# Packing the 100 image tokens of a group: 612 token columns in halves of 306 instead of 640 in halves of 320

### What is the reference?

```python
h = concat([conv(x_img) + pos, quantised_table[x_txt]], axis=1)       # 25 + 128 tokens a sample
q, k, v = (layernorm(h) @ W.T + b for W, b in ((Wq, bq), (Wk, bk), (Wv, bv)))
h = h + softmax(q @ k.T / sqrt(16) + chebyshev_bias) @ v              # 12 heads of 16
y = layernorm(h)
shared = (silu(y @ shared_gate) * (y @ shared_up)) @ shared_down      # 192 -> 384 -> 192
p = sigmoid(y @ router_w + routing_bias); w = top2_of_3(p), normalised to sum 1
routed = sum_e w[e] * ((silu(y @ gate[e]) * (y @ up[e])) @ down[e])
out = h + shared + routed
```

### Which lines change?

The image rows of the four samples stand without gaps, as rows 0 to 99 of the fifth tile. The token axis of the transposed activations and of the hidden units shrinks from 640 to 612, and a half from 320 to 306. The query, key and value stacks of the attention keep their 160 columns a sample, so the score products are as before. What reads or writes the fifth tile takes 100 rows or columns instead of 128, and the image part of the output is stored by one transfer instead of four. Two fills are new at the start, of the rest of a logits tile and of rows 96 to 127 of the fifth token tile.

```diff
--- before.py
+++ after.py
@@ -30,7 +30,9 @@
 EC = E * CH
-HALF = COLS // 2
+TOK = NB * S
+HALF = TOK // 2
+IMGS = NB * IMG
 NORD = 6
@@ -84,14 +86,14 @@
         token_ids = sb("token_ids", [P, NB], I32)
-        patches = sb("patches", [P, KCONV, P])
+        patches = sb("patches", [P, KCONV, IMGS])
         tok = sb("tok", [P, T, D])
         h1 = sb("h1", [P, T, D])
         h2 = sb("h2", [P, T, D])
 
         xn = [sb(f"xn{i}", [P, T, 2 * P]) for i in (1, 2)]
         ctx_n = sb("ctx_n", [P, D])
-        v_all = ctx_n[:]
+        v_all = ctx_n[0:IMGS]
 
@@ -101,8 +103,8 @@
 
-        x1t = sb("x1t", [P, 3, COLS], F32R)
-        x2t = sb("x2t", [P, 3, COLS], F32R)
+        x1t = sb("x1t", [P, 3, TOK], F32R)
+        x2t = sb("x2t", [P, 3, TOK], F32R)
         qk_parts = sb("qk_parts", [P, QKC, 3, COLS], BF16)
@@ -114,11 +116,11 @@
 
-        hid = sb("hid", [P, EC, COLS])
+        hid = sb("hid", [P, EC, TOK])
         flat = hid[:].rearrange("p e c -> p (e c)")
         prob_t = [flat[:, i * 4 * S:(i + 1) * 4 * S].rearrange("p (h c) -> p h c", h=4) for i in range(2)]
         prob_i = [flat[:, (8 + i) * S:(9 + i) * S] for i in range(2)]
-        CT0 = EC // 2 * COLS - NB * QUADS * P
+        CT0 = EC // 2 * TOK - NB * QUADS * P
         ctxt = flat[:, CT0:CT0 + NB * QUADS * P].rearrange("p (b t c) -> p b t c", b=NB, t=QUADS)
@@ -166,7 +168,7 @@
         gu_done, (silu_done, hid_done) = count("gu_done", 4 * EC), (count(n, 2 * EC) for n in ("silu_done", "hid_done"))
-        down_done, comb_done, out_stored = count("down_done", E * T), count("comb_done", E * T), count("out_stored", 16 * (1 + NB))
+        down_done, comb_done, out_stored = count("down_done", E * T), count("comb_done", E * T), count("out_stored", 16 * 2)
 
@@ -232,11 +234,17 @@
 
+        def n_tok(t):
+            return P if t < NB else IMGS
+
+        def tok_cols(t):
+            return slice(P * t, P * t + n_tok(t))
+
         def qk_source(i):
 
             if i % 2 == 0:
                 return ps[:, QK_BANK[i % 2], 0:NB * TXT].rearrange("p (b c) -> p b c", b=NB)
-            return ps[:, QK_BANK[i % 2], 0:NB * 32].rearrange("p (b c) -> p b c", b=NB)[:, :, 0:IMG]
+            return ps[:, QK_BANK[i % 2], 0:IMGS].rearrange("p (b c) -> p b c", b=NB)
 
@@ -301,9 +309,7 @@
                 pass_waits(sp)
-                for b in range(NB):
-                    sp.dma_start(out_g[n, b, 0:IMG, :], h2[32 * b:32 * b + IMG, NB, :]
-                                 ).then_inc(out_stored.handle, 16)
+                sp.dma_start(out_g[n, :, 0:IMG, :], h2[0:IMGS, NB, :]).then_inc(out_stored.handle, 16)
 
@@ -423,8 +429,8 @@
                 done.wait(act, n, t + 1)
-                nc.scalar.activation(xt[:, 0:2, P * t:P * (t + 1)],
-                                     ps[:, bank, 0:2 * P].rearrange("p (k c) -> p k c", k=2), ACT.Copy
+                nc.scalar.activation(xt[:, 0:2, tok_cols(t)],
+                                     ps[:, bank, 0:2 * P].rearrange("p (k c) -> p k c", k=2)[:, :, 0:n_tok(t)], ACT.Copy
                                      ).then_inc(high.handle, 1)
@@ -464,7 +470,7 @@
                 nc.scalar.activation(logits[:, 0:NB * TXT], ps[0:4, 6, 0:NB * TXT], ACT.Copy)
-                nc.scalar.activation(logits[:, NB * TXT:T * P], ps[0:4, 7, 0:P], ACT.Copy).then_inc(r_copied.handle, 1)
+                nc.scalar.activation(logits[:, NB * TXT:TOK], ps[0:4, 7, 0:IMGS], ACT.Copy).then_inc(r_copied.handle, 1)
 
@@ -512,7 +518,7 @@
                 v_mm.wait(act, g, 1)
-                nc.scalar.activation(v_all, ps[:, 7, 0:D], ACT.Copy).then_inc(v_all_done.handle, 1)
+                nc.scalar.activation(v_all, ps[0:IMGS, 7, 0:D], ACT.Copy).then_inc(v_all_done.handle, 1)
 
@@ -576,7 +582,7 @@
                         tok_kept.wait(dve, n - 1)
-                    v.tensor_tensor(tok[:, NB], ps[:, 4, 0:D], pos_bias[:], ALU.add).then_inc(img_tokens.handle, 1)
+                    v.tensor_tensor(tok[0:IMGS, NB], ps[0:IMGS, 4, 0:D], pos_bias[0:IMGS], ALU.add).then_inc(img_tokens.handle, 1)
 
@@ -600,9 +606,9 @@
                 high.wait(dve, n, t + 1)
-                src, c = ps[:, bank, 0:2 * P], slice(P * t, P * (t + 1))
-                v.tensor_tensor(xt[:, 2, c], src[:, 0:P], xt[:, 0, c].bitcast(F32), ALU.subtract)
-                v.tensor_tensor(xt[64:P, 1, c], src[64:P, P:2 * P], xt[64:P, 1, c].bitcast(F32), ALU.subtract
+                src, c, n_c = ps[:, bank, 0:2 * P], tok_cols(t), n_tok(t)
+                v.tensor_tensor(xt[:, 2, c], src[:, 0:n_c], xt[:, 0, c].bitcast(F32), ALU.subtract)
+                v.tensor_tensor(xt[64:P, 1, c], src[64:P, P:P + n_c], xt[64:P, 1, c].bitcast(F32), ALU.subtract
                                 ).then_inc(split.handle, 1)
@@ -643,7 +649,7 @@
                 v.tensor_copy(ctxt[:, b, t], ps[:, bank, 0:TXT])
-                v.tensor_copy(ctxi[:, t, 32 * b:32 * b + IMG], ps[:, bank, TXT:S]).then_inc(pv_copied.handle, 1)
+                v.tensor_copy(ctxi[:, t, IMG * b:IMG * (b + 1)], ps[:, bank, TXT:S]).then_inc(pv_copied.handle, 1)
 
@@ -716,13 +722,14 @@
                 down_done.wait(dve, n, u + 1)
+                r = slice(0, n_tok(t))
                 if not e:
-                    v.tensor_tensor(h2[:, t], ps[:, bank, 0:D], h1[:, t], ALU.add).then_inc(comb_done.handle, 1)
+                    v.tensor_tensor(h2[r, t], ps[r, bank, 0:D], h1[r, t], ALU.add).then_inc(comb_done.handle, 1)
                     return
                 comb_done.wait(dve, n, added_before(u))
                 if u == T:
                     r_step.wait(dve, n, 9)
-                v.scalar_tensor_tensor(h2[:, t], ps[:, bank, 0:D], rt[:, 7, t, e - 1:e], h2[:, t], ALU.mult, ALU.add
+                v.scalar_tensor_tensor(h2[r, t], ps[r, bank, 0:D], rt[r, 7, t, e - 1:e], h2[r, t], ALU.mult, ALU.add
                                        ).then_inc(comb_done.handle, 1)
@@ -739,6 +746,8 @@
             v.memset(v_img[:, :, :, HD:32], 0.0)
+            v.memset(logits[:, TOK:T * P], 0.0)
+            v.memset(tok[96:P, NB], 0.0)
             v.memset(ctxi[:], 1.0).then_inc(clear_done, 1)
@@ -874,7 +883,7 @@
                 for c in range(KCONV):
-                    ins = mm(ps[:, 4, 0:D], patches[:, c], w_conv[:, c], start=(c == 0), stop=(c == KCONV - 1))
+                    ins = mm(ps[0:IMGS, 4, 0:D], patches[:, c], w_conv[:, c], start=(c == 0), stop=(c == KCONV - 1))
                 ins.then_inc(conv_done.handle, 1)
@@ -889,7 +898,7 @@
             def qk(n, i):
-                c = slice(0, NB * TXT) if i % 2 == 0 else slice(NB * TXT, T * P)
+                c = slice(0, NB * TXT) if i % 2 == 0 else slice(NB * TXT, TOK)
                 at = C_QK + P * (i // 2)
@@ -897,8 +906,8 @@
             def values_all(g):
-                img = slice(NB * TXT, T * P)
-                split_mm(ps[:, 7, 0:D], slice(C_V, C_V + D), lambda k: x1t[:, k, img], True).then_inc(v_mm.handle, 1)
+                img = slice(NB * TXT, TOK)
+                split_mm(ps[0:IMGS, 7, 0:D], slice(C_V, C_V + D), lambda k: x1t[:, k, img], True).then_inc(v_mm.handle, 1)
 
@@ -913,7 +922,7 @@
                         ins = mm(ps[32 * i:32 * i + 32, 7, c:c + QUADS * HD].rearrange("p (t d) -> p t d", d=HD),
-                                 pick[:, b], v_all.rearrange("p (t q d) -> p q t d", q=4, d=HD)[:, i],
+                                 pick[0:IMGS, b], v_all.rearrange("p (t q d) -> p q t d", q=4, d=HD)[:, i],
                                  start=True, stop=True)
@@ -993,7 +1002,7 @@
                 x2_split.wait(pe, g)
-                for bank, c in ((6, slice(0, NB * TXT)), (7, slice(NB * TXT, T * P))):
+                for bank, c in ((6, slice(0, NB * TXT)), (7, slice(NB * TXT, TOK))):
                     ins = split_mm(ps[0:4, bank, 0:c.stop - c.start], slice(C_R, C_R + 4), lambda k: x2t[:, k, c], False)
@@ -1026,7 +1035,7 @@
                 for c in range(CH):
-                    ins = mm(ps[:, bank, 0:D], hid[:, CH * e + c, P * t:P * (t + 1)], w_down[:, CH * e + c],
+                    ins = mm(ps[0:n_tok(t), bank, 0:D], hid[:, CH * e + c, tok_cols(t)], w_down[:, CH * e + c],
                              start=(c == 0), stop=(c == CH - 1))
...
     x = x.transpose(0, 2, 4, 6, 1, 3, 5).reshape(G, KCONV, P, NB, IMG)
-    patches = np.zeros((G, P, KCONV, NB, 32), f32)
-    patches[..., :IMG] = x.transpose(0, 2, 1, 3, 4)
+    patches = x.transpose(0, 2, 1, 3, 4)
...
-    pick = np.zeros((NB, 32, NB, 32), f32)
+    pick = np.zeros((P, NB, 32), f32)
     for b in range(NB):
-        pick[b, :IMG, b, :IMG] = np.eye(IMG, dtype=f32)
+        pick[IMG * b:IMG * (b + 1), b, :IMG] = np.eye(IMG, dtype=f32)
...
```

More of the change, by code:

```diff
@@ L1187 @@
     ids = (grid[:, None] * 32 + grid[None, :]).reshape(-1)
-    pos = np.zeros((NB, 32, D), f32)
-    pos[:, :IMG] = i["L0_tok_pos_table"][ids]
-    conv_b = np.zeros((NB, 32, D), f32)
-    conv_b[:, :IMG] = i["L0_tok_conv_b"]
+    pos = np.zeros((P, D), f32)
```

(15 more changed lines are left out.)

### What did one profiled run look like?

The page is one execution under the profiler, slowest core; times in us unless marked ns, Lnnn a source line. Parts: engine busy times, 40 slices in busy tenths (PEclk is TensorE's granted clock), DMA queues, the critical chain, the costliest instruction groups (busy, mean ns, idle before and its releaser), DMA issues.

```text
span 827.4 us, 18272 instructions
## 1 busy us (share of the span) xinstructions
PE 780.7 (94%) x7156; PEld 665.6 (80%) x7156; DVE 495.6 (60%) x1473; ACT 300.5 (36%) x705; POOL 124.2 (15%) x174
## 2 busy tenths in 40 slices
PE   3549899999999999999999999999999999999998
PEld 2336799958997699868998599977998689976988
DVE  6565754677375863858456773758537674647433
ACT  2504443154422453144421454235531444224320
POOL 2230120211111120211202111201202102101000
PEclk8658899999999999999999999999999999999999
DMA  7830031110401022000311004000220004000000
GB/s 225 255 89 24 2 91 53 27 37 5 143 11 33 26 60 84 21 23 25 105 40 42 21 16 133 20 24 25 80 65 24 7 20 144 1 4 25 1 1 24
DMA packets 36785, 42.53 MB, mean 51 GB/s; under 512 B 9335, under 2 KB 33815, under 8 KB 36509
## 3 DMA queue, kind: packets, MB, share of 16 engines
q1 hardware_dynamic: 35163, 38.21, 15.6%
q0 software_dynamic: 1536, 3.15, 1.4%
HBM read 13.47 MB, written 4.27 MB: 21 GB/s over the span
## 4 chain that ended last, share of the span: by engine, by line
PE 83%; DVE 9%; issue 3%; DMA 2%; ACT 1%; POOL 1%; SPq 1%; ACTq 0%; DVEq 0%; POOLq 0%
PE ps L871 40%; PE ps L1029 20%; PE ps L924 7%; PE ps L969 4%; PE ps L932 3%; PE ps L965 3%; PE ps L980 2%; DVE xn L595 2%; PE ps L877 1%; PE ps L883 1%; PE ps L915 1%; DVE x1t L605 1%; DMA tok<-in_table,token_ids 1%; SPq L279 1%; DVE hid L710 1%
## 5 line engine op out<-in xcount | busy, mean ns | idle before, releaser
L871 PE MATMUL ps<-x2t,w_hi 128*128 128x320 f32 (+2 forms) x1200 | 303.3, 316 | 0.9 <-DVE x2t L605 0.9
L871 PE MATMUL ps<-x2t,w_lo 128*128 128x320 f32 (+2 forms) x800 | 241.4, 311 | 0.0
L871 PEld LDWEIGHTS ps<-x2t,w_hi 128*128 128x128 f32 (+1 forms) x1200 | 203.0, 186 | 5.2 <-issue 1.1
L1029 PE MATMUL ps<-w_down,hid 128*128 128x192 f32 x960 | 189.0, 338 | 2.5 <-DVE h L720 2.0
L710 DVE TENSOR_TENSOR hid<-sg,ps 128x320 f32<-128x320 f32 x192 | 93.7, 488 | 145.8 <-PE ps L871 123.5
L1029 PEld LDWEIGHTS ps<-w_down,hid 128*128 128x128 f32 x960 | 154.7, 191 | 11.5 <-DVE h L720 2.3
L871 PEld LDWEIGHTS ps<-x2t,w_lo 128*128 128x128 f32 (+1 forms) x800 | 148.4, 186 | 2.4
L477 ACT ACTIVATE sg<-ps 128x320 f32<-128x320 f32 x192 | 83.5, 435 | 128.4 <-PE ps L871 127.6
L459 ACT ACTIVATE hid<-ps 128x612 f32<-128x612 f32 x96 | 65.4, 682 | 107.9 <-PE ps L932 107.9
L725 DVE SCALAR_TENSOR_TENSOR h<-ps,rt,h 128x192 f32<-128x192 f32 x120 | 50.0, 417 | 51.9 <-PE ps L1029 49.5
L627 DVE TENSOR_REDUCE mx<-ps 128x4 f32<-128x612 f32 x96 | 73.9, 786 | 7.5 <-PE ps L924 7.2
(11 more groups left out here) (112 smaller groups left out, 952.9 us busy)
## 6 DMA issues: line engine op xcount, KB each, us to landing
q_stack<-qk_parts SPq DMA_DIRECT2D x48, 160.0 KB, 3.0
k_stack<-qk_parts SPq DMA_DIRECT2D x48, 160.0 KB, 3.0
q_stack<-qk_parts SPq DMA_DIRECT2D x48, 80.0 KB, 2.3
k_stack<-qk_parts SPq DMA_DIRECT2D x48, 80.0 KB, 2.0
hid<-in_w_split SPq DMA_DIRECT2D x8, 458.0 KB, 8.3
patches<-in_patches SPq DMA_DIRECT2D x8, 384.0 KB, 3.7
out<-h SPq DMA_DIRECT2D x8, 384.0 KB
w_down<-in_w_down SPq DMA_DIRECT2D x1, 1152.0 KB, 13.2
```

What stands on the lines that cost most here:

```text
L871: ins = mm(out, l, r, start=(i == 0), stop=(i == 4))
L1029: ins = mm(ps[:, bank, 0:D], hid[:, CH * e + c, P * t:P * (t + 1)], w_down[:, CH * e + c], start=(c == 0), stop=(c == CH - 1))
```

### How fast was the old version?

| | before |
|---|---|
| median of 3 runs | 827.55 us (826.08 to 827.8) |
| the profiled execution, its own time | 829.19 us |
| its span in the profile | 827.4 us |
| TensorE matmul busy (PE) | 780.7 us, 94% |
| TensorE weight load busy (PEld) | 665.6 us, 80% |
| VectorE busy (DVE) | 495.6 us, 60% |
| ScalarE busy (ACT) | 300.5 us, 36% |
| chain that ended last | PE 83%, of it line 871 40% and line 1029 20%; DVE 9% |

### Did it help?

Faster: a run takes 1.3% less time than it did.

| | before | packed |
|---|---|---|
| median | 827.12 us (826.08 to 827.8, 4 runs) | 817.0 us (814.64 to 817.42, 4 runs) |
| ratio to before | | 0.9873, 95% interval 0.9851 to 0.9895 |
| span of the profiled execution | 827.4 us | 812.8 us |

The account below looks back on a forecast made before the run. The prediction took the kernel to be bound by TensorE and summed 11.4 - 2 + 1 + 0.8 - 0.3, about -11 us, to 816.5 us, 8 times in 10 between 813.0 and 820.0 us.

Parts of the forecast that it names:

- the floor of the weight loads: Gate and up products: under full weights matmuls start no closer than near 110 ns; 320 columns, at 148.6 ns, stand above it.
- The way to the other side: Gate and up, second half from column 306: its 960 matmuls at 165 ns, time about 836 us; chance of slower 0.02.
- The size of that term: Gate and up products: about 0.42 ns a column, 5.9 ns for fourteen fewer, 11.4 us over 1920 matmuls.
- The loss in the first steps: Gate and up stage: VectorE's normalisation and hidden multiply make 6 of 24 steps lose three quarters of the gain, about 2 us.
- The image tile's router and value products: Router's and value products of the image tile: together they gain about 1 us.
- The query and key products of the image columns: Image query and key products: already at the weight floor, so they gain nothing.
- The store: End of the kernel: four store issues of 1.31 us become one, worth some 0.8 us.
- The fills at the start: Loading stage: the new fills cost at most 0.3 us.

### Why was the prediction right in its total, and where its steps missed?

**The main cause is the number of token columns that TensorE streams in the gate and up products.** With these matmuls alone put back to 320 columns the packed kernel took 826.65 us, 0.9983 of the kernel before (0.9967 to 0.9999), where the packed kernel is at 0.9873: about 9 of the 10.5 us gained hang on those columns. The prediction read this from the pace of three widths of matmul under full weights: 230 ns at 512 columns and 148.6 at 320, but 110 at 128, so that 320 lies above the floor of the weight loads. That held. The packed pace is 143.1 ns, and with 278 of the 306 columns streamed it was 130.8 ns, still a fall. The way to the other side that the prediction named, a second half read or written more slowly because it starts at column 306, did not come: the eighty matmuls that start 143.1 ns apart lie in that half.

**The size of that term: nearly right.** Fourteen columns were forecast at 5.9 ns a matmul, 11.4 us over 1920 matmuls. Eighty matmuls of the second half gave 5.5 ns (11.89 - 11.45 us over 80), which would make 10.6 us. The last group, whose stage has no work for a next group in it, shows both halves: it became 1.45 us shorter over 240 matmuls, some 0.05 us of it by the router, so about 5.8 ns a matmul and 11.2 us in all. From 306 to 278 columns the slope was 0.44 ns a column, from 320 to 306 it was 0.39. The Trainium skill (TensorE: Matmul & The Clock Gate, section "Back-to-back issue gap") gives the gap of a single matmul at full clock as N/2.4 + 2.5 ns for N columns, by which an estimate for 14 columns is 5.8 ns; the trace roughly agrees with that slope, but its gap of 148.6 ns at 320 columns is 13 ns above the 135.8 ns that the formula gives.

**The loss in the first steps: right in size, with the mechanism only half seen.** The prediction said that six of the 24 steps would lose three quarters of their gain, some 2 us, because VectorE stands in the chain there. The last group gained 1.45 us, and the undisturbed groups before it 1.17 us each: 0.28 us less, 2.0 us over seven groups. In the first six steps the last group gained 0.46 us and a middle group 0.11, so three quarters are indeed lost. But the matmuls of these steps did speed up. The timeline of PE shows it by the transposes that stand between steps (start us, duration us), of before:

```profile
575.61 0.27 PE L883 MATMUL ps<-ident,xn 128*128 128x128 f32 x1
...
577.28 0.27 PE L883 MATMUL ps<-ident,xn 128*128 128x128 f32 x1
...
578.96 0.27 PE L883 MATMUL ps<-ident,xn 128*128 128x128 f32 x1
```

and of the packed kernel:

```profile
568.11 0.27 PE L892 MATMUL ps<-ident,xn 128*128 128x128 f32 x1
...
569.73 0.27 PE L892 MATMUL ps<-ident,xn 128*128 128x128 f32 x1
...
571.34 0.27 PE L892 MATMUL ps<-ident,xn 128*128 128x128 f32 x1
```

A step takes 1.67 us before and about 1.62 us after. The saved time is given back in one wait, where the first query product of the next group needs VectorE's last split of the transposed activations. That product in the timeline of before and of after:

```profile
584.43 0.73 PE L871 MATMUL ps<-x1t,w_hi 128*128 128x512 f32 x2 [0.29 <-DVE x1t L605]
```

```profile
575.31 0.73 PE L880 MATMUL ps<-x1t,w_hi 128*128 128x512 f32 x2 [0.56 <-DVE x1t L611]
```

and the same on the two pages, summed over all groups:

```profile
L871 PE MATMUL ps<-x1t,w_hi 128*128 128x512 f32 (+1 forms) x144 | 40.9, 347 | 3.7 <-DVE x1t L605 2.4
```

```profile
L880 PE MATMUL ps<-x1t,w_hi 128*128 128x512 f32 (+1 forms) x144 | 41.9, 355 | 6.0 <-DVE x1t L611 4.7
```

TensorE's wait grew from 0.29 to 0.56 us in a group, from 2.4 to 4.7 us in all. VectorE's own row of work up to that point shrank by 0.11 us (10.22 to 10.11), which is about its six multiplies, each 14 to 15 ns shorter (488 to 474 ns). Two runs confirm it. With 278 columns on TensorE, while ScalarE and VectorE kept 306, these six steps still took 10.11 us and the wait grew to 8.8 us. With the multiply of these steps done on half of its columns, 315 ns instead of 474, they took 9.68 us, the wait fell to 1.0 us, and the kernel took 813.15 us, 0.9822 of before (0.9796 to 0.9849).

**The image tile's router and value products: right.** About 1 us was forecast, and about 1 us came. From the last hidden multiply of a group to the first of the next, where the value products lie, 0.08 us are gone in each of seven gaps, and the router's image matmuls start 50 ns apart instead of 60, five of them in each of eight groups. In the value products the image tile is the weight: with 128 columns of it the matmuls start 110 ns apart, with 100 columns 90 ns. The Trainium skill (TensorE: Matmul & The Clock Gate, section "LDWEIGHTS (loading the stationary operand)") has a weight load take its columns divided by 1.2 in ns, by which an estimate is 107 and 83 ns here; the trace agrees roughly, with 110 and 90 ns. The query and key products of the image columns stayed at 110 ns, as forecast, since their weights keep 128 columns.

**The store: wrong.** The step that failed took the 1.31 us in which SyncE issues four transfers for time on the path, and forecast 0.8 us from issuing one. With one transfer the issue is 0.67 us, yet the end comes 3.14 us after VectorE's last addition; with four put back, 2.96 us; in the kernel before, 3.08 us (827.4 - 824.32). These are single executions, but the trace of the transfers shows why nothing is gained. What they move, in GB/s in 40 equal slices from the start of the issue on (the entries ahead of the zeros are the end of an earlier store), with one transfer (809.75 to 812.61 us) and then with four put back (810.93 to 813.79 us):

```profile
GB/s 344 311 247 97 11 0 0 0 0 0 0 0 0 0 0 0 0 0 54 54 75 75 75 97 86 86 75 75 86 107 75 32 22 0 0 0 0 0 0 0
GB/s 322 322 247 76 0 0 0 0 0 0 75 75 75 32 11 43 43 97 43 43 22 86 54 86 22 75 97 54 32 11 0 0 0 0 0 0 0 0 0 0
```

With four transfers of 25 rows the first packet moves 0.74 us after the start of the issue, while SyncE is still issuing; with one of 100 rows it moves only after 1.31 us. The packets then take 1.39 and 1.06 us, and from the last packet to the end of the span 0.7 us pass in both. So the shorter issue is given back in the later first packet. The Trainium skill (DMA: Bandwidth & Descriptors, section "Anatomy of one DMA — SWDGE (gpsimd) path") puts most of a transfer's fixed cost into the completion and not the setup, as measured on another queue than this one. Here the trace does not agree: the 1.31 us ahead of the first packet are more than the 0.7 us behind the last.

**The fills at the start** were put at 0.3 us at most. No run separates them: the first hidden multiply starts at 95.21 us before and between 93.0 and 94.5 us in the five profiles with the fills, so the start varies by more than that.

The sum that the traces give is 11.2 for the columns, less 2.0 in the wait, plus about 1 for the image tile and 0 for the store: 10.2 us, against 10.1 us between the medians and an interval of the ratio of 8.7 to 12.3 us. The forecast of 11 us lies above it by the store's 0.8 and by 0.2 of the column term. That the 0.3 put down for the fills, which no run shows, takes some of this back is luck.

### What carries over to other kernels?

Before cutting the width of a matmul, read its pace from the starts of back-to-back records at two or three widths under the same weights: above the floor of the weight load, each column dropped is worth the slope, here about 0.4 ns a matmul, and at the floor nothing (110 ns at 128 columns and at 100). Then find the place where another engine holds the stage: a shorter matmul there moves its gain into the next wait, and shortening that engine's work (here 0.16 us off each of six multiplies a group, worth some 3.5 us in all) can be worth more per instruction than the matmul was. (That run left half the columns of these multiplies out; it measures what a faster multiply would be worth.) Issue time of several small transfers at the end of a kernel isn't time on the path until the landing after it is shown to move.

### What did the runs show of the hardware?

TensorE's clock at the start of the last down products differs between the profiled executions, though the wait ahead of it is the same: TensorE had stood idle for 1.97 us in the kernel before and 1.98 us in the packed one. The windows of before, in us: PE, PEld, DVE, ACT and POOL busy (instructions), granted clock, DMA share, GB/s:

```profile
804.30:806.30 2.00, 1.93 (x7) 1.93 (x8) 0.28 (x2) 0.00 (x0) 0.00 (x0) 0.59 0.00 0
806.30:808.30 2.00, 2.00 (x9) 2.00 (x8) 0.36 (x1) 0.00 (x0) 0.00 (x0) 0.55 0.00 0
```

and of the packed kernel:

```profile
791.30:793.30 2.00, 1.91 (x12) 1.92 (x13) 0.65 (x3) 0.00 (x0) 0.00 (x0) 1.00 0.00 0
```

The last 108 matmuls took 19.50 us in the one and 17.82 us in the other. In two of the four kernels of the experiments, all of them packed, the part from the last hidden multiply to the end was again 26.96 us, like the 26.85 us of before, and in two 25.06 and 25.33 us, like the 25.24 us of the packed kernel, so this does not belong to the change. In the slow windows the granted clock is near the lower of its two levels, 1.2 GHz, in the packed kernel's at the upper, 2.4 GHz.
